# Tokens of a 1024-token window turned by VectorE's 32x32 block transposes instead of TensorE transposes and ScalarE copies

### What is the reference?

```python
def mha(x, qkv_w, proj_w, proj_b, rel_table, rel_idx):
    B, N, D = x.shape
    hd = D // NUM_HEAD
    qkv = (x @ qkv_w.T).reshape(B, N, 3, NUM_HEAD, hd).transpose(2, 0, 3, 1, 4)
    q, k, v = (qkv[0], qkv[1], qkv[2])
    attn = jnp.einsum('bhnd,bhmd->bhnm', q, k) * hd ** 0.5
    bias = rel_table[rel_idx.reshape(-1)].reshape(N, N, NUM_HEAD).transpose(2, 0, 1)
    attn = jax.nn.softmax(attn + bias[None], axis=-1)
    out = jnp.einsum('bhnm,bhmd->bhnd', attn, v).transpose(0, 2, 1, 3).reshape(B, N, D)
    return out @ proj_w.T + proj_b

def tblock(x, ...):
    net = mha(x, ...) + x
    net = layernorm(net, ln_g, ln_b)
    return (net @ fc1_w.T + fc1_b) @ fc2_w.T + fc2_b + net
```

### What does the change do?

The tokens of a window are loaded by column: the partition is the place in a row and the channel group, and each run is 32 channels (128 bytes). VectorE then transposes all 32x32 blocks of a half of the window in one instruction, in steps 3 and 5, and writes `win` itself. The kind `w` is gone from TensorE's turns and ScalarE's reads; the other turns keep their steps.

```diff
-GRID_TURNS = [("w", 0, 1, 0), ("var", 0, -1, 0), ("w", 1, 1, 0), ("y", 0, -1, 0), ("k", 0, 1, 0),
...
-TURN_STEPS = range(1, 32, 2)
+GRID_TURNS = [("var", 0, -1, 0), ("y", 0, -1, 0), ("k", 0, 1, 0), ("pj", 1, -1, 0), ("k", 1, 1, 0),
...
+TURN_STEPS = [3, 7, 9, 11, 13, 15, 17, 19, 21, 23, 25, 27, 29, 31]
+WIN_STEPS = [3, 5]
...
-    tokens = sb("tokens", [P, TPP, P])
+    tokens = sb("tokens", [P, GT])
...
                 if positive(w):
-                    sp.wait_ge(made["w"], 2 * w)
-                src = net1_tokens[bass.ds((w // GN_) * GW, GW), bass.ds((w % GN_) * (GW // TPP), GW // TPP), :]
-                sp.dma_start(tokens[:, :, :].rearrange("p t c -> p (t c)"), src).then_inc(tokens_in, 16)
+                    sp.wait_ge(win_made, 2 * w)
+                for g in range(P // SQUARE):
+                    first = ((w // GN_) * GW * HW + (w % GN_) * GW) * P + g * SQUARE
+                    src = bass.AP(net1.tensor, first, [[P, GW], [HW * P, GW], [1, SQUARE]])
+                    sp.dma_start(tokens[g * SQUARE:(g + 1) * SQUARE, :].rearrange("i (t j) -> i t j", j=SQUARE), src
+                                 ).then_inc(tokens_in, 16)
...
-                if kind == "w":
-
-                    t.wait_ge(tokens_in, 16 * (v + 1))
-                    for n in range(TPP // 2):
-                        mm = t.transpose(m_ps[:, n * P:(n + 1) * P], tokens[:, half * TPP // 2 + n, :], c["ident"][:, :])
-                elif kind in ("k", "q"):
+                if kind in ("k", "q"):
                     if kind == "k" and half == 0:
-                        t.wait_ge(taken["w"], count(v, 1))
+                        t.wait_ge(win_made, count(v, 1))
...
-                if kind == "w":
-
-                    a.wait_ge(made["w"], count(v, half))
-                    if positive(v - 1):
-                        a.wait_ge(res_made, v - 1)
-                    dst = win[1 - p][:, :].rearrange("p (t j) -> p j t", j=TPP)
-                    a.activation(dst[:, half * TPP // 2:(half + 1) * TPP // 2],
-                                 m_ps[:, :].rearrange("p (j t) -> p j t", t=P), ACT.Copy).then_inc(taken["w"], 1)
-                elif kind in ("k", "q"):
+                if kind in ("k", "q"):
...
                     for half in range(2):
 
+                        if s == WIN_STEPS[half] and there(w + 1, NWIN):
+                            if half == 0:
+                                v_.wait_ge(tokens_in, 16 * (P // SQUARE) * (w + 2))
+                            if positive(w):
+                                v_.wait_ge(res_made, w)
+                            cols = slice(half * HALF, (half + 1) * HALF)
+                            v_.transpose(win[1 - p][:, cols], tokens[:, cols]).then_inc(win_made, 1)
...
-                    g.wait_ge(taken["w"], count(w, 1))
+                    g.wait_ge(win_made, count(w, 1))
```

More of the change, by code:

```diff
@@ L96 @@
 KINDS = ("w", "var", "y", "k", "q", "r", "pj", "cz", "v", "o", "t")
-GRID_TURNS = [("w", 0, 1, 0), ("var", 0, -1, 0), ("w", 1, 1, 0), ("y", 0, -1, 0), ("k", 0, 1, 0),
-              ("pj", 1, -1, 0), ("k", 1, 1, 0), ("cz", 1, -1, 0), ("q", 0, 1, 0), ("var", 1, -1, 0),
-              ("q", 1, 1, 0), ("y", 1, -1, 0), ("v", 0, 1, 0), ("pj", 0, 0, 0), ("cz", 0, 0, 0), ("v", 1, 1, 0)]
-TURN_STEPS = range(1, 32, 2)
+GRID_TURNS = [("var", 0, -1, 0), ("y", 0, -1, 0), ("k", 0, 1, 0), ("pj", 1, -1, 0), ("k", 1, 1, 0),
+              ("cz", 1, -1, 0), ("q", 0, 1, 0), ("var", 1, -1, 0), ("q", 1, 1, 0), ("y", 1, -1, 0),
+              ("v", 0, 1, 0), ("pj", 0, 0, 0), ("cz", 0, 0, 0), ("v", 1, 1, 0)]
+TURN_STEPS = [3, 7, 9, 11, 13, 15, 17, 19, 21, 23, 25, 27, 29, 31]
+WIN_STEPS = [3, 5]
 KT_RUN = 2
@@ L824, in grid_stage @@
     split_done = sem("g_split_done")
+    win_made = sem("g_win_made")
     scored = sem("g_scored")
@@ L872, in split_count @@
         return v * 4 + (2 if kind == "q" else 0) + half + 1
-    net1_tokens = bass.AP(net1.tensor, 0, [[HW * P, HW], [TPP * P, HW // TPP], [1, TPP * P]])
     with nc.Block() as block:
```

### What did one profiled run look like?

One profiled execution on the slowest core, in us unless ns is written; L12 is line 12 of the kernel. 1 busy time (PEld: TensorE's weight loads), 2 busy tenths in 40 slices (PEclk: granted clock), 3 DMA queues, 4 the chain that ended last, 5 costly groups with the idle time before them and its releaser, 6 DMA issues. The chain is left out here.

```text
span 4994.7 us, 120428 instructions
## 1 busy us (share of the span) xinstructions
PE 4698.4 (94%) x45990; PEld 3092.4 (62%) x45990; DVE 4049.3 (81%) x6550; ACT 4013.5 (80%) x6874; POOL 1214.2 (24%) x870
## 2 busy tenths in 40 slices
PE   2899999997999999999999999999999999999953
PEld 1677777764666666666666666666666666666633
DVE  5788888884888888888888888888888888888833
ACT  0677777775888888888888888888888888888844
POOL 0455555551111111211211121121111112112100
PEclk9999999997999999999999999999999999999976
DMA  6566666652112112112211211221121121122168
GB/s 230 137 160 165 164 162 159 158 139 57 44 52 56 47 48 58 51 48 53 58 45 51 56 50 47 57 58 44 53 56 46 50 56 53 47 55 58 33 264 362
DMA packets 282594, 448.09 MB, mean 90 GB/s; under 512 B 77616, under 2 KB 195888, under 8 KB 279344
## 3 DMA queue, kind: packets, MB, share of 16 engines
q1 hardware_dynamic: 264624, 386.39, 28.2%
q10 hardware_dynamic: 16400, 28.38, 1.5%
q0 software_dynamic: 1008, 25.69, 1.2%
HBM read 156.83 MB, written 77.87 MB: 47 GB/s over the span
## 5 line engine op out<-in xcount | busy, mean ns | idle before, releaser
L1127 DVE CUSTOM_DVE_ANT_0 g_score<-g_s_ps,gbias 128x1024 f32<-128x1024 f32 x1568 | 1917.7, 1223 | 560.7 <-PE g_s_ps L991 546.3
L1083 ACT ACTIVATE g_probs<-g_score,row_min 128x1024 f32<-128x1024 f32 x1568 | 1801.3, 1149 | 338.7 <-DVE row_min L1127 320.5
L975 PEld LDWEIGHTS g_t_ps<-ident,g_probs 128*128 128x128 f32 x12544 | 1452.0, 141 | 367.6 <-issue 84.6
L975 PE MATMUL g_t_ps<-ident,g_probs 128*128 128x128 f32 x12544 | 1644.6, 274 | 5.4 <-DVE g_probs_t L1137 2.7
L1137 DVE COPY g_probs_t<-g_t_ps 128x512 f32<-128x512 f32 x1568 | 1075.4, 686 | 2.8 <-PE g_t_ps L975 2.8
L1074 ACT ACTIVATE g_probs_t<-g_t_ps 128x512 f32<-128x512 f32 x1568 | 931.4, 594 | 110.4 <-PE g_t_ps L975 104.7
L991 PE MATMUL g_s_ps<-g_kstack,g_qstack 128*128 128x512 f16 x3136 | 942.5, 382 | 13.3 <-DMA g_qstack<-g_ql 13.3
L1018 PE MATMUL g_o_ps<-g_probs_t,g_vals 128*32 128x256 f32 x12544 | 839.2, 385 | 1.0 <-DVE g_probs_t L1137 0.9
L991 PEld LDWEIGHTS g_s_ps<-g_kstack,g_qstack 128*128 128x128 f16 x3136 | 243.3, 98 | 666.9 <-issue 371.7
L1183 POOL TENSOR_SCALAR fin<-g_y,out_b_g 128x512 f32<-128x512 f32 x98 | 153.4, 1565 | 1955.0 <-issue 1651.9
L1018 PEld LDWEIGHTS g_o_ps<-g_probs_t,g_vals 128*32 128x32 f32 x12544 | 327.7, 109 | 268.5 <-issue 132.7
(11 more groups left out here) (138 smaller groups left out, 5804.0 us busy)
## 6 DMA issues: line engine op xcount, KB each, us to landing
stack<-parts SPq DMA_DIRECT2D x1024, 98.0 KB
chunk<-in_x SPq DMA_DIRECT2D x49, 512.0 KB, 8.3
strip<-in_x SPq DMA_DIRECT2D x32, 784.0 KB, 7.3
net<-done_strip SPq DMA_DIRECT2D x32, 784.0 KB, 4.4
tokens<-net SPq DMA_DIRECT2D x49, 512.0 KB, 4.1
g_kstack<-g_kh SPq DMA_DIRECT2D x392, 64.0 KB, 2.0
g_kstack<-g_kl SPq DMA_DIRECT2D x392, 64.0 KB, 2.0
g_qstack<-g_qh SPq DMA_DIRECT2D x392, 64.0 KB, 2.0
```

Of the source, the lines that this page charges most:

```text
L975: mm = t.transpose(t_ps[:, k, m * P:(m + 1) * P], probs[:, b, at:at + P], c["ident"][:, :])
L1083: a.activation(probs[:, b, :], score[:, b, :], ACT.Exp, bias=row_min[:, b:b + 1], scale=-1.0, accum_out=row_sum[:, p, s:s + 1]).then_inc(e ...
L1127: v_.tensor_tensor_reduce(score[:, b, :], s_ps[:, b, :], c["gbias"][:, h, at:at + GW, :].rearrange("p r c -> p (r c)"), 1.0, 3.0e38, ALU.a ...
```

### How fast was the old version?

| | before |
|---|---|
| median time | 4994.71 us |
| the profiled execution: its own time / its span | 4997.02 / 4994.7 us |
| busy share PE / DVE / ACT / POOL | 94% / 81% / 80% / 24% |
| one window of 32 steps (1985.09 to 2058.30) | 73.21 us, of it PE 73.20, DVE 62.58, ACT 64.39, POOL 13.07 |
| granted TensorE clock in that window | 1.00 |
| PE `g_m_ps<-ident,tokens` (L942), 1500 to 4500 us | x328, 49.2 us |
| ACT `win<-g_m_ps` (L1035), 1500 to 4500 us | x82, 90.8 us, 1108 ns each |
| DMA `tokens<-net` | x49, 512 KB, 4.1 us to landing |

### What happened to the run time?

About level: a run takes 0.48% less time than it did.

The changed kernel takes 4970.09 us (median of 5 runs, 4968.78 to 4974.24) against 4994.71 us before (5 runs, 4990.01 to 4996.59): 24.6 us or 0.5% less, a ratio of 0.9952 with a 95% interval of 0.9941 to 0.9963. The profiled execution took 4968.78 us, its span 4967.2.

What follows compares the result with a forecast made beforehand. TensorE was taken as busy nearly throughout the 1024-token stage. From 4994.7 us, a gain of 0.17 us twice a window, 0.34 x 49 = 17 us, gave 4978 us likeliest, 4955 to 4998 in 8 of 10.

Steps and rivals of the forecast that it cites:

- TensorE's removed 0.44 us: Each removed set of four transposes (steps 1 and 5): its 0.44 us hardly gained, as TensorE would wait for VectorE's copy.
- ScalarE's delay: One step after each removed set: ScalarE's strided copy delays its probability copy; 0.17 us gained twice a window, 17 us.
- The sum: The predicted gain over the 1024-token stage's windows: 0.34 x 49 = 17 us.
- VectorE's transposes: Two 512-column block transposes a window, steps 3 and 5: 0.6 to 0.75 us each, mostly fitting VectorE's idle 0.3 to 0.7.
- the load in short runs: Each window's load as 4,096 packets of 128 bytes: 15 ns each, 4 us on 16 engines, needed some 17 us later.
- The forecast's way to the slower side: Short-run load takes 20 us, each window waits 3 us: 4994.7 + 49 x 3 = 5140 us; slower given 0.13.

### Why was the prediction right, and where its size fell short?

The main cause: ScalarE no longer makes the two strided copies of a window (1.1 us each), begun in steps 2 and 6 of its 32 steps (a step is one head and 128 query rows). So its copy of the transposed probabilities comes in time, and TensorE starts its next transposes 0.17 us earlier behind their score product; steps 3 and 7 became 0.19 and 0.20 us shorter. With ScalarE's copies alone put back the kernel took 4993.1 us, as before (ratio 0.9998, 0.9988 to 1.0007); with TensorE's transposes alone put back it took 4973.9, nearly as after (4970.1).

- Forecast: TensorE's removed 0.44 us are hardly gained, for the next transposes wait for VectorE's copy. That was right in size, and in its reason for the first set. Steps 1 and 2 together take 4.26 us before and after; step 1 fell from 1.75 to 1.31 us and step 2 rose from 2.51 to 2.95, with the wait for VectorE's copy in the trace. Steps 5 and 6 keep their 4.26 us too, but there most of the freed time became a wait for ScalarE's copy of the probabilities, which the prediction didn't foresee: the transposes start 0.57 and 0.71 us behind their score product. With twice the removed transposes put in, the kernel took 5012.1 us: the first four of each set fit into the gap almost free, the second four cost 0.33 and 0.44 us.
- Forecast: what is gained is ScalarE's delay, 0.17 us twice a window, 17 us. The mechanism was right and the size a little low. It measured 0.19 and 0.20 us, 0.39 x 49 = 19 us. The rows had 0.61 us between score product and transposes against a usual 0.44, a difference that came out as forecast; the steps' lengths, which hold all that follows from it, fell by a little more.
- The sum left out the start of the stage, where nothing overlaps: the first window's way from its load to the first copy of a key fell from 10.87 to 8.39 us, 2.5 us once. With TensorE's transposes and ScalarE's copies both put back, but not ahead of the first window, the kernel stayed 2.6 us below the one of before (0.5 to 10 by the interval).
- 19 + 2.5 makes 22 of the 24.6 us measured. The rest lies within the interval of the ratio, 18.5 to 29.5 us. The two profiled executions differ by 27.5 us, and there the sum closes: from the first score product of the 1024-token stage to its last it took 3581.65 us before (1183.05 to 4764.70) and 3561.94 after (1176.59 to 4738.53), 19.7 less; the way from the first load to the first score product took 2.5 less, the stages ahead took 4.0 less, and what follows the last score product 1.3. The last two run the same code in both kernels, so they aren't put down to the change: over the eight traces the stage's first load was issued anywhere from 1140.65 to 1144.96 us.
- Forecast: VectorE's transposes take 0.6 to 0.75 us and mostly fit into its idle time. Right, 702 ns each. Cut to 32 columns they took 0.20 us and the kernel 4971.5, no less than the 4970.1 of the changed kernel. The Trainium skill, "VectorE: DVE Perf Modes", section "The three transpose paths", lists VectorE's transpose of 128x128 bf16 in 32x32 blocks at 311 ns and TensorE's at 390. No run here has that form, and this case doesn't turn on such figures: neither engine's transposes cost more than 0.06 us a set where they stood, and the copy that TensorE's need out of PSUM did.
- Forecast: the load in short runs costs 15 ns a packet, 4 us a window, and has 17 us. Right, at most 17 ns and some 4.5 us. The forecast's way to the slower side was a load of 20 us, 3 us too long in each of 49 windows (5140 us; its own sum gives 5142). It didn't arise: the load was there 12 us before its use, and with runs of 4 KB in its place the kernel took 4972.3 us. The Trainium skill, "DMA: Bandwidth & Descriptors", section "Why small descriptors are slow (HBM only)", puts a fixed overhead on each packet. The trace agrees in kind: a stretch with the short-run load shows 76 us of packet time for 0.92 MB, one with the load of before 44 us for 0.85 MB. Here this cost no time.

### What carries over to other kernels?

Take work from the engine that is busiest only after asking what its next instruction waits for: here each 0.44 us taken from TensorE became a wait for a copy on another engine. The gain may sit in the helper's part of the same work, so look at which copies stand in front of a hand-over, not at how long the removed instructions were. To price such a change, put each half back alone, and then put in twice as much: if the first helping is free and the second isn't, you have measured a gap.

### What did the runs show of the hardware?

In these runs a 128x512 block transpose in float32 on VectorE took 702 ns and a 128x32 one 200 to 211 ns. ScalarE's copy of 128x512 float32 with a strided destination took 1.10 us from PSUM and 1.15 us from SBUF; one from PSUM without a stride took mostly 0.58 to 0.60 us. 4,096 runs of 128 bytes from DRAM landed about 4.5 us after their first DMA was issued, against 3.8 to 5.2 us for the same 512 KB in one DMA with runs of 4 KB.
